# Reordering the first two graph pairs of a four-layer graph kernel: shifts, operand splits, a constant and dummy matmuls

**Trace summary.** One profiled execution on the slowest core, in us unless ns is written; L12 is line 12 of the kernel. 1 busy time (PEld: TensorE's weight loads), 2 busy tenths in 40 slices (PEclk: granted clock), 3 DMA queues, 4 the chain that ended last, 5 costly groups with the idle time before them and its releaser, 6 DMA issues. The chain is left out here.

```text
span 152.2 us, 3270 instructions; the slowest of 8 cores (150.4 to 152.2 us)
## 1 busy us (share of the span) xinstructions
PE 145.1 (95%) x906; PEld 129.1 (85%) x906; DVE 109.3 (72%) x432; ACT 98.9 (65%) x234; POOL 57.3 (38%) x121
## 2 busy tenths in 40 slices
PE   7789999999999999999999999999979998989992
PEld 7689888988898888888999888889868797879991
DVE  1445768199594315394866989958899899899892
ACT  3085797579865962923897767578947588377840
POOL 3220120301601691038993018721824643425220
DMA  5799992000000000000000000000000002002264
GB/s 103 178 328 273 219 307 82 2 0 4 0 0 0 2 6 0 0 0 0 6 0 0 2 0 4 0 0 0 0 2 4 2 2 69 0 0 75 69 207 138
DMA packets 6253, 7.94 MB, mean 52 GB/s; under 512 B 726, under 2 KB 4188, under 8 KB 6236
## 3 DMA queue, kind: packets, MB, share of 16 engines
q1 hardware_dynamic: 6092, 7.62, 17.3%
q10 hardware_dynamic: 144, 0.13, 0.3%
HBM read 5.65 MB, written 2.10 MB: 51 GB/s over the span
## 5 line engine op out<-in xcount | busy, mean ns | idle before, releaser
L410 POOL TENSOR_TENSOR rstd<-var_eps,minus_half 128x2 f32<-128x2 f32 (+1 forms) x35 | 23.7, 683 | 75.1 <-DVE var_eps L672 75.0
L484 ACT ACTIVATE h_of<-xs,shift,rstd 128x256 f32<-128x256 f32 x48 | 26.1, 597 | 12.0 <-DVE shift L677 10.4
L661 DVE BATCH_NORM_STATS2 stats<-xs 128x6 f32<-128x256 f32 x64 | 23.5, 412 | 5.2 <-DMA xs<-in_x 5.2
L710 DVE SCALAR_TENSOR_TENSOR xs<-banks,xs 128x512 f32<-128x512 f32 x16 | 10.9, 687 | 10.4 <-PE banks L976 5.6
L848 PE MATMUL banks<-wts_hi,agg_hi 128*128 128x256 f32 x48 | 14.4, 300 | 0.2 <-DVE agg_lo L734 0.2
L848 PE MATMUL banks<-wts_hi,agg_lo 128*128 128x256 f32 x48 | 13.5, 281 | 0.0
L848 PE MATMUL banks<-wts_lo,agg_hi 128*128 128x256 f32 x48 | 13.5, 281 | 0.0
L848 PE MATMUL banks<-wts_hi,h2t_hi 128*128 128x512 f32 x32 | 13.0, 407 | 0.0
L848 PE MATMUL banks<-wts_hi,h2t_lo 128*128 128x512 f32 x32 | 12.6, 395 | 0.0
L848 PE MATMUL banks<-wts_lo,h2t_hi 128*128 128x512 f32 x32 | 12.6, 395 | 0.0
L855 PE MATMUL banks<-ident,h_of 128*128 128x128 f32 x64 | 9.5, 275 | 2.3 <-ACT h_of L484 1.4
(11 more groups left out here) (116 smaller groups left out, 406.6 us busy)
## 6 DMA issues: line engine op xcount, KB each, us to landing
xs<-in_x SPq DMA_DIRECT2D x7, 256.0 KB, 6.4
wts<-in_w SPq DMA_DIRECT2D x7, 256.0 KB, 8.6
out<-xs SPq DMA_DIRECT2D x7, 256.0 KB, 2.2
adj_sb<-in_adj SPq DMA_DIRECT2D x8, 128.0 KB, 7.7
xs<-in_x SPq DMA_DIRECT2D x2, 128.0 KB, 2.6
wv_t_sb<-in_wv_t SPq DMA_DIRECT2D x1, 256.0 KB, 5.1
w_att_t_sb<-in_w_att_t SPq DMA_DIRECT2D x1, 256.0 KB, 8.3
gcn_bias_row<-in_b_gcn SPq DMA_DIRECT2D x1, 128.0 KB, 6.8
```

What stands on the lines that cost most here:

```text
L410: pool.tensor_tensor(rstd[:, s, p, lo:hi], var_eps[:, s, p, lo:hi], minus_half[:, 0:hi - lo], ALU.pow)\
L484: last = act.activation(h_of[s][:, p % RING, b, :], xs[:, p, b, :], ACT.Relu, bias=shift[:, s, p, b:b + 1], scale=scale[:, p, b:b + 1])
L661: last = dve.bn_stats(stats[:, s, p, b, :], xs[:, p, b, :])
L710: dve.scalar_tensor_tensor(out=xs[:, p, lo:hi, :], in0=change, scalar=0.0, in1=xs[:, p, lo:hi, :], op0=ALU.max, op1=ALU.add).then_inc(done ...
```

**Starting point.**

| | us |
|---|---|
| time before, median of 3 runs | 153.91 (153.82 to 154.02) |
| time of the profiled execution | 153.93 |
| span of the profiled core, core 4, the slowest | 152.2 |
| span of core 6, the fastest | 150.4 |
| TensorE busy (matmuls) | 145.1 (95%) |
| VectorE busy | 109.3 (72%) |
| ScalarE busy | 98.9 (65%) |
| GpSimd busy | 57.3 (38%) |

**Reference program.**

```python
h = jnp.maximum(_layernorm(x, axis=-1), 0.0)
x = x + _L0_gnn_ref(h, adj, ...)   # Xw = h @ Wv + bv; scores from Xw @ aw; transition = normalised adj * exp(e);
                                   # H = sum over k of (transition^k h) @ Wk[k] + bk[k]; relu(H)
h = jnp.maximum(_layernorm(x, axis=-1), 0.0)
x = x + _L1_gnn_ref(h, adj, ...)   # mean over neighbours, [h, agg] @ W.T, relu
h = jnp.maximum(_layernorm(x, axis=-1), 0.0)
x = x + _L2_gnn_ref(h, adj, ...)   # GCN, relu
h = jnp.maximum(_layernorm(x, axis=-1), 0.0)
x = x + _L3_gnn_ref(h, adj, ...)   # attention with tanh-limited scores
```

**Patch.** In VectorE's order the two shifts of pair 0 go ahead of the statistics of pair 1, and the two `h0lo` of pair 0 stand next to each other. In ScalarE's order the `h0hi` of pair 0's second graph goes ahead of pair 1's normalisation. The scores' constant is read from PSUM by VectorE behind pair 1's `h0lo` and not ahead of it. `sconst` moves from bank 0 to bank 3, and pair 1's `turn0` from bank 3 to bank 1. There are 4 dummies ahead of `score` where there were 6, and 3 ahead of the first `w2` where there were 2. The buffer of the statistics loses a layer that nothing used. Everything from place 8 on in ScalarE's order and 19 on in VectorE's is as it was, and TensorE's and GpSimd's orders are kept.

```diff
 ACT_ORDER = {
-    "h0": [(0, 1), 3, 20, 23, 38, 42, 62, 76],
-    "h0hi": [(2, 7), 8, 25, 27, 46, 49, 78, 86],
-    "whi": [(4, 5), 9, 12, 39, 40, 72, 97],
-    "uhi": [6],
+    "h0": [(0, 1), 4, 20, 23, 38, 42, 62, 76],
+    "h0hi": [(2, 3), 8, 25, 27, 46, 49, 78, 86],
+    "whi": [(5, 6), 9, 12, 39, 40, 72, 97],
+    "uhi": [7],
...
 DVE_ORDER = {
-    "stats0": [(0, 1), 6, 22, 25, 35, 36, 47, 49],
-    "aggr0": [(2, 3), 8, 23, 26, 39, 40, 80, 88],
-    "vare0": [(4, 5), 9, 24, 30, 41, 42, 83, 96],
-    "shift0": [(7, 10), 11, 27, 33, 45, 46, 92, 107],
-    "h0lo": [(12, 16), 18, 37, 38, 71, 76, 122, 135],
-    "wlo_d": [(13, 14), 19, 20, 66, 68, 113, 147],
-    "ulo": [15],
-    "consts": [17],
+    "stats0": [(0, 1), 8, 22, 25, 35, 36, 47, 49],
+    "aggr0": [(2, 3), 9, 23, 26, 39, 40, 80, 88],
+    "vare0": [(4, 5), 10, 24, 30, 41, 42, 83, 96],
+    "shift0": [(6, 7), 11, 27, 33, 45, 46, 92, 107],
+    "h0lo": [(12, 13), 17, 37, 38, 71, 76, 122, 135],
+    "wlo_d": [(14, 15), 19, 20, 66, 68, 113, 147],
+    "ulo": [16],
+    "consts": [18],
...
 BANK = {
-    "sconst": [0],
+    "sconst": [3],
-    "turn0": [(0, 1), 3, 6, 4, 3, 6, 0, 1],
+    "turn0": [(0, 1), 1, 6, 4, 3, 6, 0, 1],
...
-WARM_UPS = {('turn0', 0): 16, ('turn0', 1): 2, ('score', 0): 6, ('turn0', 2): 2, ('w2', 0): 2}
+WARM_UPS = {('turn0', 0): 16, ('turn0', 1): 2, ('score', 0): 4, ('turn0', 2): 2, ('w2', 0): 3}
...
-        stats = sb("stats", [P, 5, pairs, G, 6])
+        stats = sb("stats", [P, 4, pairs, G, 6])
...
-                    last = dve.bn_stats(stats[:, s, p, b, :], xs[:, p, b, :])
+                    last = dve.bn_stats(stats[:, max(s - 1, 0), p, b, :], xs[:, p, b, :])
...
-                    last = dve.bn_aggr(moments[:, s, p, b, :], stats[:, s, p, b, :])
+                    last = dve.bn_aggr(moments[:, s, p, b, :], stats[:, max(s - 1, 0), p, b, :])
```

**Effect.** Run time went down by 0.63%.

The changed kernel takes 152.79 us (median; before, in the same rounds, 153.97 us). The ratio to the kernel before is 0.9937, with a 95% interval of 0.9920 to 0.9954: faster by about 1.0 us. The forecast was 152.4 us. The time lies in its range, but two of its terms are wrong by 0.7 us or more, in opposite directions. One of the 19 executions of the changed kernel, a slow one of 171.1 us with two cores at a granted clock of 0.81, is left out of the ratio.

A forecast was written before the change was run, and what follows sets the result against it. TensorE's order was taken to set the end, with a rigid tail behind the first `w2` product. On core 4, 1.4 us plus 0.5 less 0.25 gave 1.65 us; less a little for slack, the forecast was 152.4 us, range 152.0 to 153.1.

The forecast's parts named there:

- The shifts-first order frees the first transpose: Before the first `w2` product, core 4: pair 0's features ready near 6.2 us, first transpose starts at dummies' end, 1.4 us off.
- Two dummies less and one more, 0.25 us: Before the first `w2` product: two fewer ahead of `score` save 0.5 us, one extra before `w2` gives back 0.25 us.
- What follows the first product is rigid at 139.0 us: From first `w2` product to end: a TensorE-bound tail of 138.9 and 139.0 us on cores 4 and 6, taken as fixed.
- the head, up to the first product: Core 4, all before the first `w2` product: the terms sum to a gain of 1.65 us.
- The small surcharge for slack: A little taken off the gain because pair 1's features and the split weights now have under 1 us of slack.
- The rival that TensorE's clock falls behind fewer dummies: First 24 products take twice as long after a pause: 3.0 us more, less 1.65, giving 155.3 us; slower had chance 0.04.

**Why the prediction was right in its range and wrong in two steps.**

**Main cause.** The change made the kernel faster by about 1.0 us (ratio 0.9937, interval 0.9920 to 0.9954) through two parts of like size, which the intervals do not rank. One is where the tiles lie in SBUF: the statistics buffer became 384 bytes a partition smaller, and that alone took the kernel to 0.9957 of its time (0.9938 to 0.9976), about 0.65 us. The other is the earlier first product: orders, banks and dummies with the old buffer gave 0.9966 (0.9945 to 0.9987), about 0.5 us. Each of these two figures holds the same 0.2 us of one late wait that went away in both kernels, so they are not two terms of one sum. In the profiled executions the first product of the slowest core came at 12.58 us against 13.26 us, and the work behind it took 138.2 us against 138.9 us; 0.7 us each make the 1.4 us by which the slowest core's span fell.

**The shifts-first order frees the first transpose: right in its mechanism, wrong in what it is worth.** The forecast said that pair 0's features would be ready near 6.2 us instead of waiting behind pair 1's transfer; on core 4 they were ready near 6.55 us. But it let the first transpose start at the end of the 16 dummies, taken as 6.58 us, because one execution on one core had shown that. That end is no constant: in that very execution the dummies of the eight cores ended between 6.25 and 7.63 us. The dummies began at 1.04 us, and TensorE went over from 0.21 to 0.11 us a record at another moment on every core and in every execution. After the change the first transposes started at 6.35 to 7.59 us, with no pause recorded behind the dummies on any core, and on core 4 at 7.52 us. Instead of 1.4 us the step gave 0.5 us there (8.02 to 7.52 us). With the old orders, and the new dummies and buffer, the latest first product was at 12.54 us, so in that execution the new order would have gained the slowest cores almost nothing; the kernel took 0.9948 of the time before (0.9931 to 0.9964), which the intervals do not tell apart from the full change. This comparison is blurred: in 6 of 18 executions of the changed kernel one core's mean granted clock was 0.987 to 0.989, in none of the 5 with the old orders. Without those six the ratio of the change would be about 0.9915 (152.69 over 154.00 us, means), some 0.5 us better than with the old orders, so what the order is worth when no clock falls stays open. With 12 dummies in place of 16 the latest first product came at 11.79 us and the kernel took 152.05 us (ratio 0.9902, 0.9861 to 0.9942): it was the dummies that held it.

**Two dummies less and one more, 0.25 us: right.** From the first transpose to the first product core 4 took 5.24 us before and 4.99 us after. In the time of the whole kernel the old counts on top of the change gave 0.9947 (0.9928 to 0.9965), too close to be resolved, and blurred by the same fallen clocks, which none of its 8 executions had.

**What follows the first product is rigid at 139.0 us: wrong by 0.7 us.** Two cores with the same program agreed to 0.1 us, which shows that the order is fixed and not that a new build keeps the 139.0 us. The removed layer of the buffer, which the forecast gave no price at all, moved every later tile. About 0.45 us of the gain is spread over many products with no pause recorded, most of it over those that read the transposed, split features: from one product of `wts_lo` with `h2t_hi` to the next product, for example, it is 232.6 ns before and 228.1 ns with the smaller buffer alone. An unused tile of 128 bytes behind the old buffer gave the same 0.45 us with nothing else changed, and took the kernel to 0.9939 (0.9917 to 0.9961). So the place is shown to be the cause; why the place matters is not. Another 0.29 us, of which 0.2 us reached the end, is one late wait of TensorE that was there before and not after: one of VectorE's last shifts had run into a GpSimd product and lasted 0.70 us, against 0.37 us after the change. This wait hangs on small shifts in time and not on the buffer: it was short with the old buffer and the new orders, banks and dummies, and long with the smaller buffer and the old dummy counts.

**The total came out near because the two errors had opposite signs.** On the slowest core the head, up to the first product, gave 0.68 us instead of 1.65 us, and the tail behind it 0.7 us instead of nothing. The hit in the range is luck to that extent. The small surcharge for slack that the forecast added covers neither.

**The rival that TensorE's clock falls behind fewer dummies: not seen where it was priced, not excluded elsewhere.** The forecast priced it at 3.0 us for the first 24 products at half rate. In no profiled execution did they run at a lower rate; they took 2.94 us on core 4 after the change and 3.01 us before. The forecast's reason against it, a granted clock of 1.00 through a pause, is weak: the windows up to 6 us read 1.00 as well, while the dummies' records were still 0.21 us apart. But the executions in which one core's mean clock was 0.987 to 0.989, 3 of 8 with 12 dummies and 6 of 18 with 16, were not profiled, so a small form of this rival stays open.

**What to carry to other kernels.**

A count of dummy matmuls is not a time: read the end of the dummies on every core before building on it, since one core's end differed from another's by over 1 us, and a change that brings the real work forward can end up behind them. A kernel that drops or resizes a buffer moves all tiles behind it, and in a TensorE-bound kernel that alone can be worth as much as the reordering; test it by an unused tile before crediting the reordering. Two errors can cancel in a total, so compare the parts of the sum with the trace even where the total is right.

**What the runs showed of the hardware that was not expected.**

- TensorE's work in the same program took 0.45 us less in 113.8 us when the tiles behind one buffer lay 384 bytes a partition lower or 128 bytes higher, some products following each other after 228 ns instead of 233 ns. What in the place matters (which tiles, which boundary) stays open.
- The moment at which the dummies' records close up from 0.21 to 0.11 us varied so much that 16 dummies that began at 1.04 us ended between 6.2 and 7.8 us. I read the step as the array's half and full level, 1.2 and 2.4 GHz, though the granted clock reads 1.00 in these windows. The Trainium skill, "TensorE: Matmul & The Clock Gate", Part 1, says that the array starts at the lower level, goes to the higher one when it has been busy, and does so at a point that varies from run to run; the trace agrees in kind, and here the point lay between 3.9 and 7.2 us, a spread of 3 us.
- A VectorE shift on 128x1 elements took 0.14 us by itself and 0.70 us when it started 0.04 us behind a GpSimd product of 0.72 us; both ended together. The Trainium skill, "SBUF — State Buffer", Who interferes with whom, says that a VectorE instruction with two SBUF inputs contends with a GpSimd instruction that reads SBUF; the trace agrees.
- In 6 of 18 executions of the changed kernel one core showed a mean granted clock of 0.987 to 0.989, and these took 153.4 to 154.1 us; the other 12 took 152.5 to 153.1 us, with a mean of 152.7. In 34 executions of the kernel before, timed beside the experiments, no core was under 0.997. It also showed with 12 dummies in place of 16 on top of the change (3 of 8) and with the change but for the smaller buffer (2 of 10), and not with the smaller buffer alone, the old dummy counts, the old orders or the unused tile (24 executions in all). The three kernels that show it are those that have the new orders and the new dummy counts together. Without it the change would be worth about 0.3 us more. None of the executions in which it showed was profiled, so where in the run the clock fell, and why, stays open.
